# Output projection of a cross attention moved, batch by batch, into the norm of the routing behind it

## The chip, the cores and the metric

The kernel runs on one core of a Trainium2 chip. The metric is the device time of one launch in microseconds (us), the median over its runs. The core has five engines that run their own instruction streams and meet at semaphores: TensorE (PE in the profile: matrix products, which only write PSUM; PEld are its weight loads), VectorE (DVE), ScalarE (ACT), GpSimd (POOL) and SyncE (SP), which here only issues transfers (DMA).

## The reference

An audio tower of two layers over 8 batches of 4096 tokens of width 128. Sixteen tokens of each block of 128 are chosen, which leaves 8 batches of 512 (`h`); what follows adds to `h` four times:

```
h = select(x)
h = h + retention(layernorm(h))
h = h + top-1 of 8 experts(layernorm(h))
h = h + cross_attention(layernorm(h), video)
h = h + top-2 of 8 experts(layernorm(h))
```

The part that matters is the end of the cross attention and the beginning of the last line. The attention has 2 heads of 64, 128 videos of 64 frames; it takes the mean over the videos and then projects:

```
attn = attn.mean(axis=0)
return attn @ Wo.T + bo
```

The last line norms each token (mean and variance over its 128 values), makes 8 logits of it with `router_w`, takes the two best experts, sorts the tokens by expert, sends them through the expert layers and adds the two results, weighted, to `h`.

## The kernel before

The 4096 chosen tokens lie in SBUF as `hidden`, 128 partitions by 32 tiles (G) of 128 values; four tiles (TB) make one batch, and B is 8. All weights are float32. The program is a row of stages (blocks). Each block gives every engine its own code, and a barrier of all engines stands between two blocks. Inside a block the order on an engine is the order in which the code is written; there is no planner. Buffers are taken from SBUF and PSUM when a block's context opens and given back when it closes.

The stages around the change:

- The attention (L1646 to L1865) leaves its sums in two tiles that each hold one head (`head_sums`). Its last operation is a copy by ScalarE (L1813).
- The output projection (L1868 to L1920) is a block by itself, in loops over the batches. GpSimd adds the bias `bo` to the rows of `hidden` (L1879). ScalarE copies the two heads' sums of a batch into `stage`, a ring of two (L1890). TensorE multiplies them by `wo2`: four tiles by two sides, eight products of 128 columns for a batch (L1907; the profile has two records for each) into `psY`, a ring of two PSUM banks. VectorE adds `psY` to `hidden` (L1920).
- The second routing (`route_and_mix` with `top` 2, L985) begins with a norm, batch by batch. VectorE takes the statistics of four tiles (L208), normalises the batch before (L217), then makes mean and variance (L223) and the variance plus epsilon (L226) of the new one. GpSimd makes the reciprocal root (L157). TensorE turns the four normalised tiles (L1097, transposes), ScalarE copies them out of PSUM (L1078), and TensorE makes the 8 logits of each token (L1105, products of 8 columns), one batch behind. When all logits are there, VectorE adds the router's bias (L1145) and goes on with the choice of experts, which ends in the tables that the mixing stage reads.
- SyncE issues the loads of the second expert layer's weights at the start of that block (L1051 to L1060): the router first, on whose arrival TensorE waits (L1089) before its first instruction.

`LayerNorm.batches` (L201) writes VectorE's part. Its loop runs one turn more than there are batches, so that the normalising of batch b-1 stands in the turn of batch b, behind the statistics of b:

```
for b in range(B + 1):
    if b < B:
        ... bn_stats of batch b
    if b > 0:
        dve.wait_ge(self.root_ready, b)
        ... normalise batch b - 1, then_inc(ready)
    if b < B:
        ... bn_aggr and square of batch b
```

`K.values` and `K.keys` are the attention's values and keys (8192 and 16384 numbers a partition). They are kept to the end of the kernel, although nothing reads them behind the attention.

Of the kernel before, what the change touches and what calls it, by code (L numbers as in the profile page):

```python
# [20 lines left out]
ALU = mybir.AluOpType  # L21
# [163 lines left out]
class LayerNorm:  # L185
# [15 lines left out]
    def batches(self, dve, hidden, rows, ready, ring=B, used=None, landed=None, aside=None):  # L201

        for b in range(B + 1):
            if b < B:
                if landed:
                    dve.wait_ge(landed[b], 16 * TB)
                for g in range(b * TB, (b + 1) * TB):
                    dve.bn_stats(self.stats[:, g, :], hidden[:, g, :]).then_inc(self.steps, 1)  # L208
# [776 lines left out]
def route_and_mix(nc, a, K, top, out=None):  # L985
# [10 lines left out]
    with ExitStack() as ctx:  # L996
# [14 lines left out]
        with ExitStack() as inner:  # L1011
            sbr, psr, _ = allocators(nc, inner, phase + "route")
            norm = LayerNorm(nc, inner, phase + "norm")
            normed = sbr("normed", [P, G, width])
            router = sbr("router", [P, E])
            router_bias = sbr("router_bias", [P, E])
            normT = sbr("normT", [P, 2, L])
# [17 lines left out]
            lane_hot, tile_token = sbr("lane_hot", [P, HOTS, PART, P], F32R), sbr("tile_token", [P, HOTS, PART, tiles], F32R)  # L1035
# [3 lines left out]
            psC, psN = psr("psC", [P, 512]), psr("psN", [P, 512])  # L1039
# [8 lines left out]
            with nc.Block() as block:  # L1048
# [34 lines left out]
                @block.gpsimd  # L1083
                def _(pool):
                    norm.roots(pool, K)

                @block.tensor
                def _(pe):
# [32 lines left out]
                    for g in range(G):  # L1121
                        mm = pe.matmul(psN[:, 0:E], all_ones[:], picks[:, g, :], start=(g == 0), stop=(g == G - 1))
# [12 lines left out]
                def _(dve):  # L1135
# [6 lines left out]
                    norm.batches(dve, K.hidden, normed, norm_ready)  # L1142
# [34 lines left out]
                    steps.then(dve.tensor_tensor(many[:], psN[:, 0:E, None].to_broadcast([P, E, G]),  # L1177
# [50 lines left out]
        with ExitStack() as inner:  # L1228
# [7 lines left out]
            w1_tile = sbe("w1_tile", [P, W1S, F])  # L1236
# [240 lines left out]
        with ExitStack() as inner:  # L1477
            sbb, _, _ = allocators(nc, inner, phase + "back")
            back = sbb("back", [P, top, G, D])
# [30 lines left out]
def cross_attention(nc, a, K):  # L1510
# [16 lines left out]
    with ExitStack() as ctx:  # L1527
# [340 lines left out]
        with ExitStack() as inner:  # L1868
            sbo, pso, _ = allocators(nc, inner, "crossout")
            psY = pso("psY", [P, 2, L])  # L1870
            stage = sbo("stage", [P, 2, H1, 2, L // 2])
            bias_added, out_ready, out_added, staged = sem("bias_added"), sem("out_ready"), sem("out_added"), sem("staged")
            with nc.Block() as block:
                @block.gpsimd
                def _(pool):
                    pool.wait_ge(out_bias_in, 16)
                    with pool.Fori(0, B) as b:
                        rows = K.hidden[:, ds(b * TB, TB), :]
                        pool.tensor_tensor(rows, rows, bo_all[:, None, :].to_broadcast([P, TB, D]), ALU.add).then_inc(bias_added, 1)  # L1879

                @block.scalar
                def _(act):
                    with act.Fori(0, B // 2) as it:
                        for s in range(2):
                            b = it * 2 + s


                            act.wait_ge(out_ready, b + 1)
                            for h in range(H1):
                                ins = act.activation(stage[:, s, h].rearrange("p side r -> p (side r)"), head_sums[h][:, ds(b * L, L)], ACT.Copy)  # L1890
                            ins.then_inc(staged, 1)

                @block.tensor
                def _(pe):

                    pe.nop().then_inc(out_ready, 2)
                    with pe.Fori(0, B // 2) as it:
                        for s in range(2):
                            b = it * 2 + s
# [3 lines left out]
                            for i in range(TB):  # L1903
                                h, m = i // (TB // H1), i % (TB // H1)
                                for side in range(2):

                                    mm = pe.matmul(psY[:, s, i * D:(i + 1) * D], stage[:, s, h, side, m * P:(m + 1) * P], K.wo2[:, side, :],  # L1907
                                                   start=(side == 0), stop=(side == 1), skip_group_check=True)
                            mm.then_inc(out_ready, 1)

                @block.vector
                def _(dve):
                    dve.nop().then_inc(out_added, 2)
                    with dve.Fori(0, B // 2) as it:
                        for s in range(2):
                            b = it * 2 + s
                            dve.wait_ge(bias_added, b + 1)
# [36 lines left out]
```

## Time and profile before

| what | us |
|---|---|
| median of 3 runs (2577.09 to 2588.21) | 2585.72 |
| profiled execution | 2583.01 |
| its span | 2581.2 |
| TensorE busy in the span | 2170.3 (84%) |
| VectorE busy | 2060.5 (80%) |
| ScalarE busy | 1820.6 (71%) |
| GpSimd busy | 1548.5 (60%) |

Most of the span, from 460 to 2205 us or so, is the attention, in which all four engines are busy; the shares above are its shares. The stage of the change is short and lies behind it: the projection from 2210.35 to 2228.66 and the norm of the second routing from 2229.01 to 2256.67. It has to be read from its own rows: which instruction starts when, and in brackets how long the engine had been idle and who ended that. The granted clock (PEclk) is the share of TensorE's full 2.4 GHz that it had in a stretch; it shows two levels, 1.00 and 0.50 (1.2 GHz), and a value between them for a stretch that holds a change.

### The profile page before, as it was taken

To read this page: it belongs to the slowest core of one execution; us is meant where nothing else is said; L and a number is where in the kernel's file an instruction comes from. 1 tells how busy PE (TensorE), PEld (TensorE's weight loads), DVE (VectorE), ACT (ScalarE), POOL (GpSimd) and SP (SyncE) were. 2 spreads that over 40 slices of the span, in tenths; PEclk is the share of its full clock that TensorE was granted. 3 is DMA by queue.
4 is the path that set the end of the run, shared out by engine and by line. 5 is a ranking of instruction groups with operands and counts; after the bars stand their busy time and mean duration, and the time that the engine had idled before them with its cause. 6 is when DMAs were issued, how large, how long until landed. Compare 5 with 4: busy or idle time off the path is not lost. (4 is left out here: it accounts for less than half of the span.)

```text
span 2581.2 us, 49526 instructions
## 1 busy us (share of the span) xinstructions
PE 2170.3 (84%) x12119; PEld 1489.3 (58%) x12120; DVE 2060.5 (80%) x3589; ACT 1820.6 (71%) x6048; POOL 1548.5 (60%) x1693
## 2 busy tenths in 40 slices
PE   4567097673899999999999999999999999757773
PEld 2333076663566666666666666666666666657673
DVE  5843987304899999999999999999999999564444
ACT  2234253232799999999999999999999999315552
POOL 2643712363577777777777777777777777415553
PEclk9855597796899999999999999999999999768987
DMA  6410002342000000000000000000000000234345
GB/s 215 141 23 0 0 1 75 92 123 64 1 1 0 1 1 0 0 0 0 0 0 0 0 0 0 0 0 0 0 0 0 0 0 0 58 86 116 116 115 140
DMA packets 79678, 88.30 MB, mean 34 GB/s; under 512 B 22656, under 2 KB 56448, under 8 KB 77568
## 3 DMA queue, kind: packets, MB, share of 16 engines
q1 hardware_dynamic: 61184, 66.12, 8.7%
q0 software_dynamic: 8192, 16.87, 2.5%
q10 hardware_dynamic: 10240, 4.59, 0.7%
q8 instruction: 26, 0.43, 0.1%
q14 instruction: 36, 0.29, 0.0%
HBM read 73.87 MB, written 13.68 MB: 34 GB/s over the span
## 5 line engine op out<-in xcount | busy, mean ns | idle before, releaser
L1847 POOL TENSOR_TENSOR attend_weights<-attend_weights,attend_scales 128x512 f32<-128x512 f32 x1024 | 1046.4, 1043 | 438.8 <-DVE attend_scales L1759 438.8
L1736 DVE TENSOR_REDUCE attend_maxima<-attend_psL 128x16 fp32r<-128x1024 f32 x512 | 621.4, 1214 | 3.5 <-PE attend_psL L1658 3.5
L1807 ACT ACTIVATE attend_turned<-attend_psT 128x512 f32<-128x512 f32 x1024 | 549.4, 591 | 4.8 <-PE attend_psT L1677 4.7
L1753 DVE TENSOR_REDUCE attend_sums<-attend_weights 128x12 f32<-128x768 f32 (+1 forms) x512 | 551.0, 1076 | 0.4 <-ACT attend_weights L1790 0.3
L1677 PE MATMUL attend_psT<-consts,attend_weights 128*128 128x128 f32 x4096 | 532.5, 273 | 2.3 <-POOL attend_weights L1847 0.9
L1677 PEld LDWEIGHTS attend_psT<-consts,attend_weights 128*128 128x128 f32 x4096 | 475.9, 140 | 54.8 <-POOL attend_weights L1847 8.9
L1690 PE MATMUL attend_psA<-attend_turned,attend_chunk_values 128*64 128x512 f32 x2048 | 496.5, 606 | 0.8 <-ACT attend_turned L1807 0.8
L1657 PE MATMUL attend_psL<-keys,attend_q_high 128*128 (+1 forms) x1024 | 468.2, 457 | 6.6 <-ACT attend_weights L1801 4.7
L1658 PE MATMUL attend_psL<-keys,attend_q_low 128*128 (+1 forms) x1024 | 406.6, 397 | 0.0
L1793 ACT ACTIVATE attend_weights<-attend_weights 128x512 f32<-128x512 f32 x512 | 323.6, 632 | 77.9 <-DVE attend_weights L1746 77.6
L1746 DVE TENSOR_TENSOR attend_weights<-attend_psL,attend_maxima 128x512 f32<-128x512 f32 x512 | 338.4, 661 | 31.1 <-issue 0.2
L1657 PEld LDWEIGHTS attend_psL<-keys,attend_q_high 128*128 128x128 f32 x1024 | 192.3, 188 | 280.4 <-issue 205.3
L1799 ACT ACTIVATE attend_weights<-attend_psL,attend_maxima 128x64 f32<-128x64 f32 x1024 | 307.7, 314 | 11.7 <-DVE attend_maxima L1736 11.7
L1801 ACT ACTIVATE attend_weights<-attend_psL,attend_maxima 128x64 f32<-128x64 f32 x1024 | 240.4, 339 | 0.0
L1690 PEld LDWEIGHTS attend_psA<-attend_turned,attend_chunk_values 128*64 128x64 f32 x2048 | 124.2, 136 | 190.7 <-issue 190.7
L1799 ACT ACTIVATION_READ_ACCUMULATOR attend_weights<-attend_psL,attend_maxima 128x1 f32 x1024 | 209.4, 204 | 0.0
L1658 PEld LDWEIGHTS attend_psL<-keys,attend_q_low 128*128 128x128 f32 x1024 | 194.4, 190 | 17.9 <-issue 3.6
L1287 POOL DMA_INDIRECT moe2mix_rows<-normed,moe_source x72 | 69.8, 970 | 132.6 <-DVE moe2mix_scale L1439 68.8
L1790 ACT ACTIVATE attend_weights<-attend_psL 128x512 f32<-128x512 f32 x256 | 148.9, 582 | 0.4 <-PE attend_psL L1667 0.4
L1377 ACT ACTIVATE moe2mix_hidT<-moe2mix_psH,moe_b 128x128 f32<-128x128 f32 x288 | 82.7, 381 | 65.0 <-remote 45.1
L1433 DVE TENSOR_TENSOR moe2mix_result<-moe2mix_psY,moe_b 128x128 f32<-128x128 f32 x72 | 21.0, 291 | 114.9 <-PE moe2mix_psY L1336 58.6
L1430 DVE TENSOR_TENSOR moe1mix_result<-moe1mix_psY,moe_b 128x128 f32<-128x128 f32 x40 | 11.5, 292 | 114.5 <-PE moe1mix_psY L1331 71.4
(320 smaller groups left out, 2923.9 us busy)
## 6 DMA issues: line engine op xcount, KB each, us to landing
moe2mix_w_tile<-in_L_ffn_w_dram SPq DMA_DIRECT2D x72, 256.0 KB
select_xbuf<-in_x_dram SPq DMA_DIRECT2D x16, 1024.0 KB, 4.8
moe1mix_w_tile<-in_L_ffn_W_dram SPq DMA_DIRECT2D x40, 256.0 KB
select_emb<-L_attn_video_embeds_dram ACTq DMA_DIRECT2D x16, 256.0 KB, 3.1
moe2back_back<-result SPq DMA_DIRECT2D x8, 512.0 KB, 7.2
normed<-moe2route_normed SPq DMA_DIRECT2D x4, 520.0 KB, 8.2
normed<-moe1route_normed SPq DMA_DIRECT2D x4, 512.0 KB, 4.0
moe1back_back<-result SPq DMA_DIRECT2D x4, 512.0 KB, 6.1
```

Of the source, the lines that this page charges most:

```text
L1657: pe.matmul(psL[:, j, :], q_high[h][:, tile], K.keys[:, ds(key, KC)], start=True, stop=False, skip_group_check=True)
L1658: pe.matmul(psL[:, j, :], q_low[h][:, tile], K.keys[:, ds(key, KC)], start=False, stop=(SHIFTED_BY[j] != "TensorE"), skip_group_check=True ...
L1677: mm = pe.matmul(psT[:, j % 2, k * P:(k + 1) * P], weights[:, 4 * parity + j, k * P:(k + 1) * P], ident, is_transpose=True, start=(k == 0) ...
L1690: mm = pe.matmul(psA[part, :], chunk_values[:, parity, k, :], turned[:, parity, k, :], start=(first and k < 2), stop=(k >= SUB - 2), skip_ ...
L1736: dve.tensor_reduce(maxima[:, both, :].rearrange("p j v -> p (j v)"), psL[:, both, :].rearrange("p j (v f) -> p (j v) f", f=FR), X, ALU.ma ...
L1746: dve.tensor_tensor(videos(weights[:, 4 * parity + j, :]), videos(psL[:, j, :]), maxima[:, j, :, None].bitcast(F32).to_broadcast([P, VC, F ...
L1753: dve.tensor_reduce(sums[:].rearrange("p j v -> p (j v)")[:, left], weights[:].rearrange("p j (v f) -> p (j v) f", f=FR)[:, left], X, ALU. ...
L1793: act.activation(into, into, ACT.Exp).then_inc(exped, 1)
L1799: ins = act.activation(into[:, video], psL[:, j, video], ACT.Exp, bias=shift, accum_out=sums[:, 4 * parity + j, v:v + 1])
L1801: ins = act.activation(into[:, video], psL[:, j, video], ACT.Exp, bias=shift)
L1807: act.activation(turned[:, parity, :, j * P:(j + 1) * P], psT[:, j % 2, :].rearrange("p (k q) -> p k q", k=SUB), ACT.Copy).then_inc(turned ...
L1847: pool.tensor_tensor(w, w, scales[:, s, :, None].to_broadcast([P, VC, FR]), ALU.mult).then_inc(normalised, 1)
```

## The change

The block of the output projection is gone. Its four parts become the class `CrossOut`, whose pieces are called from within the second routing's block: the bias from GpSimd's code, the copies into `stage` from ScalarE's, the products from TensorE's and the additions, through a new argument `complete` of `LayerNorm.batches`, from VectorE's. The second routing now runs inside the attention's context, because it reads `head_sums`. To have room, its larger buffers (normalised rows, `stage`, the turned rows, later the first expert weights and the rows read back) are laid over `K.values`, and the one-hot tables over `K.keys`; the order listings and the profile then name them `values` and `keys`. The counts of the experts (`psN`) move into the bank of the ranks (`psC`), which frees a bank of PSUM for `psY`.

```diff
-    def batches(self, dve, hidden, rows, ready, ring=B, used=None, landed=None, aside=None):
+    def batches(self, dve, hidden, rows, ready, ring=B, used=None, landed=None, aside=None, complete=None):
 
         for b in range(B + 1):
             if b < B:
+                if complete:
+                    complete(b)
...
+class CrossOut:
...
+    def add_bias(self, pool, b):
+        if b == 0:
+            pool.wait_ge(self.bias_in, 16)
+        rows = self.K.hidden[:, b * TB:(b + 1) * TB, :]
+        pool.tensor_tensor(rows, rows, self.bias[:, None, :].to_broadcast([P, TB, D]), ALU.add).then_inc(self.bias_added, 1)
+
+    def put(self, act, b):
+        if b >= 2:
+
+            act.wait_ge(self.out_ready, b - 1)
+        for h in range(H1):
+            ins = act.activation(self.stage[:, b % 2, h].rearrange("p side r -> p (side r)"), self.head_sums[h][:, b * L:(b + 1) * L], ACT.Copy)
+        ins.then_inc(self.staged, 1)
+
+    def project(self, pe, b):
+        pe.wait_ge(self.staged, b + 1)
+        if b >= 2:
+
+            pe.wait_ge(self.out_added, b - 1)
+        for i in range(TB):
+            h, m = i // (TB // H1), i % (TB // H1)
+            for side in range(2):
+                mm = pe.matmul(self.psY[:, b % 2, i * D:(i + 1) * D], self.stage[:, b % 2, h, side, m * P:(m + 1) * P], self.K.wo2[:, side, :],
+                               start=(side == 0), stop=(side == 1), skip_group_check=True)
+        mm.then_inc(self.out_ready, 1)
+
+    def add(self, dve, b):
+        dve.wait_ge(self.bias_added, b + 1)
+        dve.wait_ge(self.out_ready, b + 1)
+        rows = self.K.hidden[:, b * TB:(b + 1) * TB, :].rearrange("p i d -> p (i d)")
+        dve.tensor_tensor(rows, rows, self.psY[:, b % 2, :], ALU.add).then_inc(self.out_added, 1)
+        dve.wait_ge(self.out_added, b + 1)
...
-            normed = sbr("normed", [P, G, width])
+            normed = (free_values(K)[:, 0:G * width].rearrange("p (g w) -> p g w", g=G) if heads
+                      else sbr("normed", [P, G, width]))
...
-            psC, psN = psr("psC", [P, 512]), psr("psN", [P, 512])
+            psC = psr("psC", [P, 512])
+            psN = psC[:, G * E:G * E + E]
+            lead = CrossOut(nc, inner, K, *heads) if heads else None
...
                 def _(act):
                     act.nop().then_inc(normT_copied, 2)
+                    if lead:
+                        lead.put(act, 0)
+                        lead.put(act, 1)
                     for b in range(B):
+                        if lead and b + 2 < B:
+                            lead.put(act, b + 2)
                         act.wait_ge(normT_ready, b + 1)
...
-                    norm.roots(pool, K)
+                    if lead:
+                        for b in range(3):
+                            lead.add_bias(pool, b)
+                    for b in range(B):
+                        norm.roots(pool, K, b, b + 1)
+                        if lead and b + 3 < B:
+                            lead.add_bias(pool, b + 3)
...
+                    if lead:
+                        lead.project(pe, 0)
+                        lead.project(pe, 1)
                     turn_rows(0)
                     for b in range(1, B):
+                        if lead and b + 1 < B:
+                            lead.project(pe, b + 1)
                         turn_rows(b)
                         rate(b - 1)
                     rate(B - 1)
...
-                    norm.batches(dve, K.hidden, normed, norm_ready)
+                    norm.batches(dve, K.hidden, normed, norm_ready, complete=(lambda b: lead.add(dve, b)) if lead else None)
...
-            w1_tile = sbe("w1_tile", [P, W1S, F])
+            w1_tile = free_values(K)[:, 0:W1S * F].rearrange("p (s f) -> p s f", s=W1S) if heads else sbe("w1_tile", [P, W1S, F])
...
-                            act.wait_ge(out_ready, b + 1)
-                            for h in range(H1):
...
-                            pe.wait_ge(staged, b + 1)
...
-                            pe.wait_ge(out_added, b + 1)
...
-                            dve.wait_ge(bias_added, b + 1)
-                            dve.wait_ge(out_ready, b + 3)
...
+        route_and_mix(nc, a, K, 2, out, (head_sums, bo_all, out_bias_in))
...
-        cross_attention(nc, a, K)
-        route_and_mix(nc, a, K, 2, out)
+        cross_attention(nc, a, K, out)
```

On TensorE, between the attention's last product and the routing's ratings, the program had this order before. The projection is a loop of two batches a turn (the two rows of `crossout_psY`); the turnings write `psT`, the ratings `psR`:

```order
1163 L1907 MATMUL crossout_psY<-wo,crossout_stage 128x128 x8
1164 L1900 REGISTER_ALU
1165 L1907 MATMUL crossout_psY<-wo,crossout_stage 128x128 x8
1166 L1897 REGISTER_ALU
1167 L1897 COMPARE_AND_BRANCH
1168 L1873 UNCONDITIONAL_BRANCH
1169 L1087 UNCONDITIONAL_BRANCH
1170 L1097 MATMUL moe2route_psT<-consts,moe2route_normed 128x128 x8
1171 L1105 MATMUL moe2route_psR<-moe2route_router,moe2route_normT 128x8 x4
1172 L1097 MATMUL moe2route_psT<-consts,moe2route_normed 128x128 x4
1173 L1105 MATMUL moe2route_psR<-moe2route_router,moe2route_normT 128x8 x4
```

All products of the projection stood ahead of all turnings. In the changed program TensorE has, from the same place on (`values` is now the stage, the normalised rows and the turned rows):

```order
1161 L1024 MATMUL crossout_psY<-wo,values 128x128 x16
1162 L1168 MATMUL moe2route_psT<-consts,values 128x128 x4
1163 L1024 MATMUL crossout_psY<-wo,values 128x128 x8
1164 L1168 MATMUL moe2route_psT<-consts,values 128x128 x4
1165 L1176 MATMUL moe2route_psR<-moe2route_router,values 128x8 x4
1166 L1024 MATMUL crossout_psY<-wo,values 128x128 x8
1167 L1168 MATMUL moe2route_psT<-consts,values 128x128 x4
1168 L1176 MATMUL moe2route_psR<-moe2route_router,values 128x8 x4
1169 L1024 MATMUL crossout_psY<-wo,values 128x128 x8
```

The products of batches 0 and 1 still stand ahead; those of batch 2 have moved behind the turning of batch 0, those of batch 3 behind the turning of batch 1 and the rating of batch 0, and so on.

On VectorE, two batches of the norm before:

```order
1091 L208 BN_STATS moe2norm_stats<-hidden 128x6 x4
1092 L217 TENSOR_SCALAR moe2route_normed<-hidden,moe2norm_mv,moe2norm_root 128x128 x4
1093 L223 BN_AGGR moe2norm_mv<-moe2norm_stats 128x2 x4
1094 L226 TENSOR_SCALAR moe2norm_square<-moe2norm_mv 128x4
1095 L208 BN_STATS moe2norm_stats<-hidden 128x6 x4
```

and the same place in the changed program (`values` is the normalised rows):

```order
1079 L1032 TENSOR_TENSOR hidden<-hidden,crossout_psY 128x512
1080 L210 BN_STATS moe2norm_stats<-hidden 128x6 x4
1081 L219 TENSOR_SCALAR values<-hidden,moe2norm_mv,moe2norm_root 128x128 x4
1082 L225 BN_AGGR moe2norm_mv<-moe2norm_stats 128x2 x4
1083 L228 TENSOR_SCALAR moe2norm_square<-moe2norm_mv 128x4
1084 L1032 TENSOR_TENSOR hidden<-hidden,crossout_psY 128x512
```

The addition of batch b has moved in ahead of its statistics, and so ahead of the normalising of batch b-1.

## Rows read from the trace of the kernel before

**Rows 1.** Chain that ended last: start us, us, what; its first piece.
```profile
2558.23 0.05 issue
```

**Rows 2.** Timeline, ScalarE: start us, us, engine line op out<-in xcount, idle before.
```profile
2209.26 0.60 ACT L1813 ACTIVATE cross_mixedT<-attend_psA 128x512 f32<-128x512 f32 x1 [2.12 <-PE attend_psA L1690]
2210.42 0.63 ACT L1890 ACTIVATE crossout_stage<-cross_normT 128x512 f32 x1 [0.57 <-PEq L1896]
```

**Rows 3.** Timeline, VectorE, from the projection to the logits.
```profile
2215.41 0.69 DVE L1920 TENSOR_TENSOR hidden<-hidden,crossout_psY 128x512 f32 x1 [14.75 <-POOL hidden L1879]
2217.26 0.69 DVE L1920 TENSOR_TENSOR hidden<-hidden,crossout_psY 128x512 f32 x1 [1.16 <-PE crossout_psY L1907]
...
2227.97 0.69 DVE L1920 TENSOR_TENSOR hidden<-hidden,crossout_psY 128x512 f32 x1 [1.10 <-PE crossout_psY L1907]
...
2233.46 0.86 DVE L208 BATCH_NORM_STATS2 moe2norm_stats<-hidden 128x6 f32<-128x128 f32 x4
...
2235.70 0.38 DVE L223 BATCH_NORM_AGGREGATE moe2norm_mv<-moe2norm_stats 128x2 f32<-128x6 f32 x4
2236.11 0.17 DVE L226 TENSOR_SCALAR moe2norm_square<-moe2norm_mv 128x4 f32<-128x4 f32 x1
2236.19 0.86 DVE L208 BATCH_NORM_STATS2 moe2norm_stats<-hidden 128x6 f32<-128x128 f32 x4
2237.41 1.12 DVE L217 TENSOR_SCALAR moe2route_normed<-hidden,moe2norm_mv,moe2norm_root 128x128 f32<-128x128 f32 x4 [0.35 <-POOL moe2norm_root L157]
...
2256.67 0.42 DVE L1145 TENSOR_TENSOR moe2route_logits<-moe2route_psR,moe2route_router_bias 128x256 f32<-128x256 f32 x1 [4.50 <-PE moe2route_psR L1105]
```

**Rows 4.** Timeline, TensorE, attention's end, projection and norm.
```profile
2205.36 1.09 PE L1677 MATMUL attend_psT<-consts,attend_weights 128*128 128x128 f32 x8
...
2211.62 16.19 PE L1907 MATMUL crossout_psY<-wo,crossout_stage 128*128 128x128 f32 x128 [2.40 <-ACT crossout_stage L1890]
...
2238.58 1.12 PE L1097 MATMUL moe2route_psT<-consts,moe2route_normed 128*128 128x128 f32 x4
2239.49 1.72 PE L1105 MATMUL moe2route_psR<-moe2route_router,moe2route_normT 128*128 128x8 f32 x8
2241.31 1.12 PE L1097 MATMUL moe2route_psT<-consts,moe2route_normed 128*128 128x128 f32 x4
...
2249.50 1.11 PE L1097 MATMUL moe2route_psT<-consts,moe2route_normed 128*128 128x128 f32 x4
...
2252.23 1.11 PE L1097 MATMUL moe2route_psT<-consts,moe2route_normed 128*128 128x128 f32 x4
```

**Rows 5.** Stretches: length; PE, PEld, DVE, ACT, POOL busy; PEclk, DMA share, GB/s.
```profile
2212.00:2213.00 1.00, 1.00 (x7) 1.00 (x6) 0.00 (x0) 0.61 (x2) 1.00 (x2) 0.50 0.00 0
...
2215.00:2216.00 1.00, 1.00 (x10) 1.00 (x9) 0.59 (x1) 0.63 (x2) 1.00 (x2) 0.88 0.00 0
...
2230.00:2232.00 2.00, 0.00 (x0) 0.00 (x0) 1.57 (x12) 0.00 (x0) 1.02 (x1) 1.00 0.47 179
...
2240.00:2248.00 8.00, 7.68 (x37) 7.40 (x37) 7.04 (x39) 1.60 (x4) 2.83 (x4) 0.50 0.59 102
```

**Rows 6.** Timeline, GpSimd: bias of all batches, root of one.
```profile
2210.35 9.90 POOL L1879 TENSOR_TENSOR hidden<-hidden,cross_bo_all 128x512 f32 x8 [4.82 <-SPq L1873]
...
2236.36 1.01 POOL L157 TENSOR_TENSOR moe2norm_root<-moe2norm_square,consts 128x4 f32<-128x4 f32 x1 [1.72 <-DVE moe2norm_square L226]
```

**Rows 7.** Stretches of the expert stage, columns as in Rows 5.
```profile
2340.00:2342.00 2.00, 0.60 (x3) 0.30 (x2) 0.90 (x5) 1.20 (x6) 0.00 (x0) 0.88 0.06 18
2342.00:2344.00 2.00, 1.37 (x7) 1.37 (x8) 1.33 (x5) 2.00 (x10) 1.53 (x2) 0.50 0.75 183
...
2348.00:2350.00 2.00, 2.00 (x19) 2.00 (x18) 1.59 (x8) 1.40 (x6) 0.73 (x1) 0.91 0.10 37
```

**Rows 8.** Timeline, SyncE's queue: issue of the router's load.
```profile
2228.93 0.35 SPq L1051 DMA_DIRECT2D moe2route_router<-in_L_ffn_router_w_dram  x1
```

**Rows 9.** DMA issues by line: KB each, median us to landing.
```profile
moe2route_router<-in_L_ffn_router_w_dram SPq DMA_DIRECT2D x1, 4.0 KB, 1.6
```

More of the change, by code:

```diff
@@ L982, in retention, with free_values, __init__, route_and_mix @@
         clear_semaphores(nc, s_const, y_added)
-def route_and_mix(nc, a, K, top, out=None):
+def free_values(K):
+    return K.values[:].rearrange("p h k e -> p (h k e)")
+class CrossOut:
+    def __init__(self, nc, ctx, K, head_sums, bias, bias_in):
+        sb, ps, sem = allocators(nc, ctx, "crossout")
+        self.K, self.head_sums, self.bias, self.bias_in = K, head_sums, bias, bias_in
+        self.psY = ps("psY", [P, 2, L])
+        self.stage = free_values(K)[:, G * ROW[2]:G * ROW[2] + 2 * H1 * L].rearrange("p (s h side r) -> p s h side r", s=2, h=H1, side=2)
+        self.bias_added, self.out_ready, self.out_added, self.staged = sem("bias_added"), sem("out_ready"), sem("out_added"), sem("staged")
+    def add_bias(self, pool, b):
[25 more added lines that the diff above has]
+        dve.wait_ge(self.out_added, b + 1)
+def route_and_mix(nc, a, K, top, out=None, heads=None):
     last = top == 2
@@ L1034, in route_and_mix @@
             tile_of, lane_of = sbr("tile_of", [P, top * G]), sbr("lane_of", [P, top * G])
-            lane_hot, tile_token = sbr("lane_hot", [P, HOTS, PART, P], F32R), sbr("tile_token", [P, HOTS, PART, tiles], F32R)
+            if heads:
+                free = HOTS * PART * P
+                lane_hot = K.keys[:, 0:free].rearrange("p (h j l) -> p h j l", h=HOTS, j=PART)
+                tile_token = K.keys[:, free:free + HOTS * PART * tiles].rearrange("p (h j t) -> p h j t", h=HOTS, j=PART)
+            else:
+                lane_hot, tile_token = sbr("lane_hot", [P, HOTS, PART, P], F32R), sbr("tile_token", [P, HOTS, PART, tiles], F32R)
             token1, filled = sbr("token1", [P, tiles]), sbr("filled", [P, tiles])
@@ L1121, in _ @@
                     for g in range(G):
-                        mm = pe.matmul(psN[:, 0:E], all_ones[:], picks[:, g, :], start=(g == 0), stop=(g == G - 1))
+                        mm = pe.matmul(psN, all_ones[:], picks[:, g, :], start=(g == 0), stop=(g == G - 1), skip_group_check=True)
                     mm.then_inc(ranks_ready, 1)
@@ L1175, in _ @@
                     dve.wait_ge(ranks_ready, 1)
-                    steps.then(dve.tensor_tensor(many[:], psN[:, 0:E, None].to_broadcast([P, E, G]),
+                    steps.then(dve.tensor_tensor(many[:], psN[:, :, None].to_broadcast([P, E, G]),
                                                  K.const("tiles128")[:, None, :].to_broadcast([P, E, G]), ALU.is_gt))
@@ L1478, in route_and_mix @@
             sbb, _, _ = allocators(nc, inner, phase + "back")
-            back = sbb("back", [P, top, G, D])
+            back = free_values(K)[:, 0:top * G * D].rearrange("p (k g d) -> p k g d", k=top, g=G) if heads else sbb("back", [P, top, G, D])
             back_in, added, stored = [sem(f"back_in{q}") for q in range(4)], sem("added"), sem("stored")
@@ L1507, in _, with cross_attention @@
                             dve.wait_ge(added, q * top + k + 1)
-def cross_attention(nc, a, K):
+def cross_attention(nc, a, K, out):
     with ExitStack() as ctx:
@@ L1865, in _ @@
                     steps_of(pool, step)
[L1868 to L1885, printed above, removed]
-                            act.wait_ge(out_ready, b + 1)
-                            for h in range(H1):
[L1890 to L1899, printed above, removed]
-                            pe.wait_ge(staged, b + 1)
-                            pe.wait_ge(out_added, b + 1)
[L1903 to L1916, printed above, removed]
-                            dve.wait_ge(bias_added, b + 1)
-                            dve.wait_ge(out_ready, b + 3)
-                            rows = K.hidden[:, ds(b * TB, TB), :].rearrange("p i d -> p (i d)")
-                            dve.tensor_tensor(rows, rows, psY[:, s, :], ALU.add).then_inc(out_added, 1)
```

3 lines of the change are left out of this document (2 added, 1 removed).

## The prediction

> **What bounds the kernel now.** I read the timeline of each engine from the end of the attention to the first logits of the second routing, then the table of stretches for the granted clock. The chain that ended last covers only the last 23 us, the read-back of the results [rows 1], and says nothing of this place; but every stage stands behind the one ahead of it, so a shift of the routing moves the whole end by the same amount, as long as no stage behind it had slack. Of the kernel's 2583.01 us (profiled execution; span 2581.2) the change rebuilds only what lies between the last ScalarE copy of the attention, which ends at 2209.86 [rows 2], and VectorE's logits at 2256.67 [rows 3]: 46.8 us. The forecast is the shift of that second point. The profiled execution stands 2.7 us under the median of the three runs, 2585.72, which themselves range over 11 us.
>
> In these 46.8 us two things follow each other. First the output projection: 128 matmul records from 2211.62 over 16.19 us, eight batches of 16 records [rows 4]; VectorE's additions follow each other in 1.85 us from the first to the second and in 1.79 us on average over the last six steps (2217.26 to 2227.97) [rows 3]. Then the norm: VectorE takes 2.73 us a batch (statistics at 2233.46 and 2236.19 [rows 3]; the same step parts TensorE's turnings at 2238.58 and 2241.31 [rows 4]). There its normalising waits 0.35 us for GpSimd's root [rows 3], and TensorE, at half clock, is busy 7.68 of 8.00 us [rows 5]: a turning (four transposes) 0.91 us, from 2238.58 to 2239.49, and a rating (8-column products) 1.82 us, from 2239.49 to 2241.31 [rows 4].
>
> **The change part by part.** Removed: one stage with its entry and exit, and all 8 separate projection steps. Added to the norm, per batch: on GpSimd one addition of the bias (9.90 us for eight, 1.24 each [rows 6]), on ScalarE two stage copies, on TensorE one projection burst, on VectorE one addition (0.69, with its wait for itself 0.74).
>
> What decides is the order on two engines. VectorE normalises batch b-1 only after it has added batch b, and that addition waits for burst b. TensorE has burst b+1 behind the turning of batch b-1, which waits for normalised b-1. From batch 2 on, the two thus wait for each other in turn, and one cycle is a sum, not a maximum:
>
> turning + rating + burst + addition + statistics + normalising.
>
> VectorE's share: addition 0.74, statistics 0.86 and normalising 1.12 [rows 3], with two handovers of 0.05 (normalising ended at 2238.53, the turning started at 2238.58 [rows 3, 4]): 2.8 us. The 0.35 us wait for the root goes, since the root (1.01 us [rows 6]) is long done when the burst ends; it is worth 2.5 us over eight batches if the cycle were VectorE's, and nothing here. GpSimd's 1.24 + 1.01 us a batch, ScalarE's two copies (about 0.6 each [rows 2]) and its copy of the turned rows lie under the other engines, the stage copies a whole cycle ahead of their burst; if that cover went they would cost 1.2 us a cycle (a rival below).
>
> TensorE's share hangs on the clock. A burst took 1.79 us at clock 1.00 and 3.6 to 3.7 us at 0.50: the first started at 2211.62 [rows 4] and was added at 2215.41 [rows 3], and the clock went from 0.50 to 0.88 in 2215 to 2216 [rows 5]. At 0.50 (1.2 GHz) the cycle is 0.91 + 1.82 + 3.6 + 2.8 = 9.1 us. At 1.00 (2.4 GHz) turning is about 0.5 (eight transposes in 1.09 us in the attention [rows 4]), rating about 0.9 (no row at full clock; the half of 1.82 by the burst's ratio, an estimate, and no less than the turning and no more than 1.82), the burst 1.8: 6.0 us. So each cycle lies between 6.0 and 9.1.
>
> Which level? The clock fell from 1.00 to 0.50 around 2212 after 2.40 us without a matmul [rows 4, 5], and in the expert stage at 2342 after a stretch in which TensorE was busy 0.60 of 2.00 us; it came back only near 2348, after some 5 us of nearly unbroken matmuls [rows 7]. Turnings and ratings alone, 96% busy, left it at 0.50 for all of 2240 to 2248 [rows 5]. In the new cycle at full clock there are 2.8 us without TensorE and 1.4 us of turning and rating around 1.8 us of burst, and at half clock the burst is 3.6 us with 5.5 us of those between. That looks like the stretches in which the clock fell and not like those that raised it, so I take 0.50 for every cycle but the first, and the middle of both for that one.
>
> The Trainium skill (TensorE: Matmul & The Clock Gate, section HAM oscillation — how this bites in real kernels) tells of a loop in which each burst of matmuls is followed by a wait, so that TensorE is back at the lower clock whenever the next burst starts. By it alone all six cycles would be at 0.50, which makes the sum 23.6 instead of 22.5; the trace agrees with it at 2212, after 2.40 us [rows 4, 5].
>
> The sum, in the places of the profile. The router's load is now issued at the start of this stage, 0.3 us after the barrier, about 2210.2, and lands 1.6 us later [rows 8, 9], so TensorE starts at 2211.9 instead of 2211.62. Burst 0 at half clock ends at 2215.6, burst 1 at 2217.4. With VectorE's 2.8 batch 0 is normalised at 2220.2. The first cycle has no rating: between 5.1 and 7.3, I take 6.2. Five full cycles of 9.1: 45.5. Batch 6 is normalised at 2271.9; batch 7 needs 0.41 + 0.17 + 1.1 for its root + 1.12 + handovers, 2.9: 2274.8. From the last turning to the logits before took 4.44 us (2252.23 to 2256.67 [rows 3, 4]), the same after: 2279.2. That is 22.5 later than 2256.67: 2583.0 + 22.5 = 2605.5, so 2606.
>
> Edits with one answer: normalised rows, stage, turned rows, expert weights and read-back lie in the values' place, the one-hot tables in the keys', and the counts share a bank with the ranks. These are the same instructions of the same shapes behind the same barriers; no row shows a place making an operation faster or slower, so I bound them by 2 us to either side (less than the 11 us between the runs) and take 0. The weight loads are issued 18 us sooner; nothing in this stage waits for them, and the mixing starts tens of us later, so no gain. That they run beside the bursts costs at most what it cost VectorE before: the batches at 2238.58 to 2241.31 (loads running, DMA share 0.59 still in 2240 to 2248 [rows 5]) and at 2249.50 to 2252.23 [rows 4] take the same 2.73, so 0.
>
> **The rivals.**
> 1. The clock holds through the cycles. For it: after the last burst before, at about 2227.8, it still held 1.00 through 2230 to 2232 with TensorE idle [rows 5], longer than the 2.8 us of a cycle. Then 2220.2 + 5.1 + 5 x 6.0 + 2.9 + 2.4 (tail at full clock) = 2260.6, +3.9, so 2587. Against it: 2212, fallen after 2.40 us. The Trainium skill (same page, section Why this matters for your kernels) would have the clock stay up as long as there are no long idle gaps between bursts; if 2.8 us counts as short, it is this case.
> 2. The clock rises and falls from cycle to cycle, half of the five at 6.0: 22.5 - 7.8 = +14.7, so 2598. For it: the burst at half clock is 3.6 us long, about what raised the clock at 2215.
> 3. The faster side: the burst is not held by the turning ahead of it. Then TensorE has 0.5 + 0.9 + 1.8 = 3.2 us a batch at full clock and VectorE 0.74 + 2.73 - 0.35 = 3.1; from 2215.6, eight of these less the 1.1 us of normalising that the first lacks, then the last root (1.1) and normalising (1.1): 2241.7, and with the tail of 4.44 the logits at 2246.2: -10.5, so 2572.5. It decides from the point where burst b+1 is ahead of turning b-1 on TensorE, and the rows of the order show it behind.
> 4. ScalarE's stage copies enter the cycle (they wait for a burst and stand around the copy of the turned rows): 1.2 x 6 = +7, so 2613. Against it: in its order the copies of batch b+2 come ahead of the copy of turned batch b.
>
> **How the numbers follow.** Chances: forecast 0.67 (own range 2600 to 2611), rival 1 0.10, rival 2 0.13, rival 3 0.04, rival 4 0.06. The range 2592 to 2613 leaves out rivals 1 and 3 and the edge of the others. 0.5% is 13 us, about what a measurement of this kernel can tell from no change; from 2585.72 slower starts at 2598.7. Slower: 0.67 + 0.06 + half of rival 2 = 0.79. Faster: half of rival 3 with the runs' spread, 0.03. Within 0.5%: the rest, 0.18.
>
> **What would show it.** On VectorE each addition idle for several us on the burst, and in TensorE's rows a turning idle on normalising in every batch, with some 9 us between turnings; the granted clock near 0.50 from 2220 on; the logits some 69 us after the attention's last copy instead of 46.8. Additions about 3.1 us apart would make the forecast wrong in its order, additions 6.0 apart in its clock. A shift behind the logits would be a cost that I took as 0.

## The result and the profile after

The changed kernel takes 2599.83 us (median of 10 runs, 2593.37 to 2607.64) against 2584.68 us for the kernel before (10 runs on the same chip): a ratio of 1.0062, 95% interval 1.0046 to 1.0078, which is 16.0 us more (11.9 to 20.2). The forecast was 2606, range 2592 to 2613. Runs of each kernel fall into two groups about 8 us apart (2577 to 2579 and 2583 to 2588 before, 2593 to 2597 and 2602 to 2608 after), of which the later holds eight of the ten runs before but only five of the ten after, so that the means differ by 17.5 us within the earlier group and 19.0 within the later, and not by 16.0. Whole times of single executions (the profiled ones took 2583.01 before and 2595.8, span 2593.9, after) therefore compare badly, and below I compare the *stretch*: from the end of attention's last ScalarE copy to the start of VectorE's logits. Before it was 46.81 us [rows 2, 3].

Timeline of the changed kernel, first ScalarE, then VectorE (start us, us, engine, line, operation, out<-in, idle before and what ended it):
```profile
2202.15 0.60 ACT L1889 ACTIVATE cross_mixedT<-attend_psA 128x512 f32<-128x512 f32 x1 [2.12 <-PE attend_psA L1766]
...
2210.61 0.69 DVE L1032 TENSOR_TENSOR hidden<-hidden,crossout_psY 128x512 f32<-128x512 f32 x1
2212.12 1.77 DVE L219 TENSOR_SCALAR values<-hidden,moe2norm_mv,moe2norm_root 128x128 f32<-128x128 f32 x4
2217.71 0.69 DVE L1032 TENSOR_TENSOR hidden<-hidden,crossout_psY 128x512 f32<-128x512 f32 x1 [3.33 <-PE crossout_psY L1024]
...
2251.65 0.69 DVE L1032 TENSOR_TENSOR hidden<-hidden,crossout_psY 128x512 f32<-128x512 f32 x1 [5.76 <-PE crossout_psY L1024]
2260.66 0.69 DVE L1032 TENSOR_TENSOR hidden<-hidden,crossout_psY 128x512 f32<-128x512 f32 x1 [5.90 <-PE crossout_psY L1024]
...
2270.49 0.42 DVE L1221 TENSOR_TENSOR moe2route_logits<-moe2route_psR,moe2route_router_bias 128x256 f32<-128x256 f32 x1 [4.49 <-PE moe2route_psR L1176]
```
The stretch is now 2270.49 - 2202.75 = 67.74 us, 20.9 us more. Behind the logits 323.4 us are left of the span, against 324.5 before: the loss is not there. Attention ended 7.1 us earlier in this execution than in that of before; the stretch leaves that out.

Where before each addition but the first waited 1.10 to 1.16 us for its burst (the products of one batch) [rows 3], each from the third on now waits 3.33 to 5.90. The other half of the ring is in TensorE's timeline, of which these are the first turning and five of the six that follow a burst, with the work between two pairs of them:
```profile
2213.94 0.66 PE L1168 MATMUL moe2route_psT<-consts,values 128*128 128x128 f32 x4 [3.78 <-DVE values L219]
...
2220.38 0.66 PE L1168 MATMUL moe2route_psT<-consts,values 128*128 128x128 f32 x4 [2.77 <-DVE values L219]
2220.87 0.96 PE L1176 MATMUL moe2route_psR<-moe2route_router,values 128*128 128x8 f32 x8
2221.68 3.66 PE L1024 MATMUL crossout_psY<-wo,values 128*128 128x128 f32 x16
2228.11 0.72 PE L1168 MATMUL moe2route_psT<-consts,values 128*128 128x128 f32 x4 [2.77 <-DVE values L219]
...
2245.45 0.97 PE L1168 MATMUL moe2route_psT<-consts,values 128*128 128x128 f32 x4 [2.77 <-DVE values L219]
...
2254.32 1.11 PE L1168 MATMUL moe2route_psT<-consts,values 128*128 128x128 f32 x4 [2.77 <-DVE values L219]
2255.23 1.71 PE L1176 MATMUL moe2route_psR<-moe2route_router,values 128*128 128x8 f32 x8
2256.79 3.76 PE L1024 MATMUL crossout_psY<-wo,values 128*128 128x128 f32 x16
2263.33 1.11 PE L1168 MATMUL moe2route_psT<-consts,values 128*128 128x128 f32 x4 [2.77 <-DVE values L219]
```
VectorE waits for the burst, TensorE waits for the normalised batch, each in every cycle, and VectorE's share is 2.77 us in all six. The last cycle shown, from 2254.32 to 2263.33, is 9.01 us.

The stretches from one turning to the next, and four shorter ones for the clock (length; busy time of PE, PEld, DVE, ACT, POOL; PEclk; DMA share, GB/s):
```profile
2213.94:2220.38 6.44, 3.66 (x21) 3.37 (x21) 3.04 (x16) 1.63 (x3) 2.26 (x2) 0.74 0.67 143
2220.38:2228.11 7.73, 4.96 (x28) 4.70 (x28) 3.02 (x16) 1.63 (x3) 2.27 (x2) 0.78 0.10 1
2228.11:2236.74 8.63, 5.85 (x28) 5.56 (x29) 3.04 (x16) 1.63 (x3) 2.26 (x2) 0.53 0.00 1
2236.74:2245.45 8.71, 5.94 (x28) 5.75 (x28) 3.03 (x16) 1.63 (x3) 2.26 (x2) 0.68 0.01 3
2245.45:2254.32 8.87, 6.09 (x28) 5.80 (x29) 3.04 (x16) 1.63 (x3) 1.02 (x1) 0.51 0.00 0
2254.32:2263.33 9.01, 6.24 (x29) 5.94 (x29) 3.04 (x16) 0.60 (x1) 1.01 (x1) 0.50 0.00 0
...
2222.00:2224.00 2.00, 2.00 (x11) 2.00 (x11) 0.00 (x0) 0.70 (x2) 1.16 (x1) 0.50 0.00 0
2226.00:2228.00 2.00, 0.00 (x0) 0.00 (x0) 1.97 (x10) 0.00 (x0) 0.00 (x0) 1.00 0.00 0
2229.00:2242.00 13.00, 10.23 (x48) 9.93 (x48) 3.03 (x14) 3.14 (x6) 4.15 (x4) 0.50 0.01 2
2243.00:2244.00 1.00, 0.00 (x0) 0.00 (x0) 0.96 (x4) 0.00 (x0) 0.00 (x0) 1.00 0.00 0
```
In each of the first six rows PE's and DVE's busy times add up to the length within 0.3 us: the two engines work in turn. The clock of the cycles is 0.50 to 0.78, and where it is 1.00 in the short stretches TensorE has nothing to do: 0.00 busy at 2226 and at 2243. Of the work itself, little caught the high clock: above all the turning and the rating at 2220, with 0.66 and 0.96 us.

### The profile page after: what moved, and what is told of

It reads as the page before. It is cut to its first block and busy times, and to the rows that moved or that the text cites. A ratio compares the mean times of both kernels' runs of the same rounds, so it can differ in the third digit from the quotient of the medians.

```text
span 2593.9 us, 49411 instructions
## 1 busy us (share of the span) xinstructions
PE 2180.5 (84%) x12119; PEld 1502.5 (58%) x12120; DVE 2060.9 (79%) x3589; ACT 1819.8 (70%) x6048; POOL 1548.5 (60%) x1693
```

## The experiments

All seven kernels are made from the changed one. The stretch is read from one profiled execution of each, and the clock in it is that execution's; the ratio is that of the runs to those of the kernel before on the same chip.

| kernel | stretch, us | against 46.81 | ratio (95% interval) |
|---|---|---|---|
| changed kernel | 67.74 | +20.9 | 1.0062 (1.0046 to 1.0078) |
| bursts apart from the norm | 46.14 | -0.7 | 0.9997 (0.9983 to 1.0012) |
| TensorE kept busy | 53.48 | +6.7 | 1.0025 (1.0009 to 1.0041) |
| normalising first | 49.12 | +2.3 | 1.0011 (0.9995 to 1.0027) |
| burst two batches ahead | 39.19 | -7.6 | 0.9968 (0.9953 to 0.9982) |
| and bias early | 35.75 | -11.1 | 0.9959 (0.9945 to 0.9974) |
| and 19 fill-in products | 35.04 | -11.8 | 0.9949 (0.9930 to 0.9968) |
| and 10 of them | 32.06 | -14.8 | 0.9939 (0.9917 to 0.9961) |

The ratios, of some 2580 us, and the stretches tell the same for every kernel; for the changed one the interval's upper end is 0.7 us short of the stretch. The last four kernels are faster than the one before; among themselves their intervals overlap, so that their order rests on the stretches alone. Behind the logits the nine executions have 323.4 to 327.2 us left; all issue the mixing's first load 45 us behind the logits, so the spread is that of the stages from there on, and what makes it is not shown. Of the run times that were expected (in us, below), five were missed: medians of 2588.94 with TensorE kept busy, 2568.06 with the burst two batches ahead, and 2572.19, 2567.61 and 2572.31 for the last three.

**Is it the order or the places?** Bursts, additions, bias and stage copies of all batches stand ahead of the norm again, in the changed kernel's block and places:
```
-  lead.project(pe, 0); lead.project(pe, 1); turn_rows(0)
+  for b in range(B): lead.project(pe, b)
+  turn_rows(0)
...
-  norm.batches(..., complete=lambda b: lead.add(dve, b))
+  for b in range(B): lead.add(dve, b)
+  norm.batches(...)
```


> The changed kernel's places in memory and its merged code, but with the order of before: all eight bursts, additions, bias additions and stage copies ahead of the norm, which then runs for all batches. Own theory (the places, the shared bank and the merging cost nothing, the order costs all): the stretch from attention's last ScalarE copy to the logits is 46-48 us as before (46.8), and the run is 2582-2588 us, that is, the same as before within 0.2 per cent. Rival A (the new places cost): the stretch or the part behind the logits stays 3 us or more above before's 46.8 and 324.5. Rival B (the new places gain something, the freed turning buffers for instance, which the order hides): the stretch comes out 3 us or more below 46.8.

VectorE's rows of this kernel, the last two additions and the logits (attention's last copy ended at 2208.81):
```profile
2225.10 0.69 DVE L1032 TENSOR_TENSOR hidden<-hidden,crossout_psY 128x512 f32<-128x512 f32 x1 [1.10 <-PE crossout_psY L1024]
2226.88 0.69 DVE L1032 TENSOR_TENSOR hidden<-hidden,crossout_psY 128x512 f32<-128x512 f32 x1 [1.10 <-PE crossout_psY L1024]
...
2254.95 0.42 DVE L1217 TENSOR_TENSOR moe2route_logits<-moe2route_psR,moe2route_router_bias 128x256 f32<-128x256 f32 x1 [4.49 <-PE moe2route_psR L1171]
```
The wait is back to the 1.10 of before [rows 3], the stretch to 46.14 us. The new places, the shared bank and the missing barrier between the two stages are worth 0.7 us between them; all of the changed kernel's loss is the order's.

**How much of it is the clock?** The changed order, with nine products more after each burst from the third on, so that TensorE doesn't stand still:
```
   lead.project(pe, b + 1)
+  for n in range(9):
+      pe.matmul(psI[:, n % 2, :], K.ident_r[:], K.keys[:, 0:512], start=True, stop=True, ...)
   turn_rows(b)
```


> The changed kernel in its own order, with nine more 512-column products after each burst from the third on (identity times keys into a PSUM tile that is free there; their results are not used), so that TensorE has work in the 2.8 us in which it waits for the normalised batch. Theory that the clock makes the ring's turns long (9.0 us at 0.50 against 6.0 at 1.00): with TensorE never idle the clock stays at 1.00, nine products take 9 x 0.22 = 2.0 us and hide in the gap, a turn takes 6.0-6.4 us, the stretch from attention's last copy to the logits falls from 67.7 to 49-53 us and the run to 2580-2588. Rival (the length lies in the order and the clock adds little, or the clock doesn't rise for such work): at 0.50 nine products take 9 x 0.43 = 3.9 us, 1.1 us more than the gap, and the stretch grows by up to 6 x 1.1 to 72-75 us, the run to 2604-2608.

One cycle in TensorE's timeline, and a stretch of four cycles (columns as above):
```profile
2238.41 0.66 PE L1168 MATMUL moe2route_psT<-consts,values 128*128 128x128 f32 x4 [0.67 <-DVE values L219]
2238.91 0.96 PE L1178 MATMUL moe2route_psR<-moe2route_router,values 128*128 128x8 f32 x8
2239.72 2.03 PE L1024 MATMUL crossout_psY<-wo,values 128*128 128x128 f32 x16
2241.51 2.34 PE L1190 MATMUL moe2route_psI<-keys,ident_r 128*128 128x512 f32 x9
2244.52 0.65 PE L1168 MATMUL moe2route_psT<-consts,values 128*128 128x128 f32 x4 [0.68 <-DVE values L219]
...
2232.00:2256.00 24.00, 21.67 (x148) 18.73 (x148) 11.69 (x55) 5.50 (x10) 6.55 (x6) 1.00 0.01 1
```
The clock holds 1.00 and the cycle is 6.11 us instead of 9.01. More work on TensorE makes the stretch 14.3 us shorter. What is left, 6.7 us over before, goes with the ring itself: at full clock each addition in these cycles still waits 3.01 us for its burst. The stretch is 0.5 us over the expected band, the run 0.9.

**Open the ring on TensorE's side.** Burst b+2 instead of b+1 goes ahead of turning b, and ScalarE makes its stage copies one batch earlier to suit (its lines are left out here):
```
   lead.project(pe, 0); lead.project(pe, 1)
+  lead.project(pe, 2)
   turn_rows(0)
   for b in range(1, B):
-      if b + 1 < B: lead.project(pe, b + 1)
+      if b + 2 < B: lead.project(pe, b + 2)
```


> This kernel is the changed one with TensorE's order alone moved: burst b+2 (the projection products of batch b+2), not burst b+1, goes ahead of turning b, and ScalarE makes its stage copies one batch earlier to suit. Own theory (the cost is the serial ring normalise b-1 -> turn b-1 -> rate -> burst b+1 -> add b+1 -> normalise b, closed by TensorE's order): the ring is opened, so a batch takes the larger of VectorE's own sum (0.74 + 0.86 + 1.12 plus gaps, about 3.1 us) and TensorE's own (about 3.2 us at a clock of 1.00, about 6.3 at 0.50). The stretch from the end of attention's last ScalarE copy to the logits, 67.7 us in the changed kernel, comes down to 36-38 us if the clock stays up and to 58 at most if it stays low; the run is 2570-2577 us if it stays up, 2590 at most if not. The long idle times ahead of the additions, 5.5-5.9 us each, shrink below 1 us at the high clock. Rival A (what costs is the new place in memory, the merged code or the shared PSUM bank, not the order): the stretch stays at 66-69 us and the run at 2597-2603. Rival B (GpSimd's roots and bias additions set the pace): the stretch stays above 60 us at either clock and the additions go on waiting.

GpSimd's bias addition and the normalising beside it: the first of its four instructions alone, then the four of a batch with and of one without an addition beside them; last a stretch (columns as above):
```profile
2214.82 1.27 POOL L1006 TENSOR_TENSOR hidden<-hidden,cross_bo_all 128x512 f32<-128x512 f32 x1
...
2215.17 1.01 DVE L219 TENSOR_SCALAR values<-hidden,moe2norm_mv,moe2norm_root 128x128 f32<-128x128 f32 x1
...
2226.24 1.78 DVE L219 TENSOR_SCALAR values<-hidden,moe2norm_mv,moe2norm_root 128x128 f32<-128x128 f32 x4
2229.94 1.10 DVE L219 TENSOR_SCALAR values<-hidden,moe2norm_mv,moe2norm_root 128x128 f32<-128x128 f32 x4
...
2218.00:2235.00 17.00, 14.75 (x129) 14.20 (x128) 16.28 (x70) 6.21 (x12) 8.65 (x9) 1.00 0.08 2
```
No addition but the first waits any more, the clock stays at 1.00 from 2218 to 2235, and with a stretch of 39.19 us the kernel is faster than before. VectorE is busy 16.28 of these 17 us and now sets the pace. The same instructions, one burst and its stage copies earlier in their engines' order, have a stretch 28.5 us shorter than in the changed kernel. It fell short of the expected 36 to 38: VectorE's step was 3.69 us, not 3.1, since normalising takes 1.78 us in each batch in which GpSimd adds a bias meanwhile. The first of its instructions stands from 2215.17 to 2216.18, until GpSimd's (2214.82 + 1.27 = 2216.09) is done; the other three go on at their usual pace.

**Open it on VectorE's side.** Batch b-1 is normalised ahead of the addition of batch b:
```
   for b in range(B + 1):
+      if b > 0: normalise(b - 1)
       if b < B: complete(b); statistics(b)
-      if b > 0: normalise(b - 1)
```


> The changed kernel with VectorE's order alone moved: it normalises batch b-1 ahead of the addition of batch b, not behind it. That opens the same ring on VectorE's side, and lays bare the wait for GpSimd's root of batch b-1 that the addition covered. Own theory: VectorE's step becomes addition 0.74 + statistics 0.86 + wait for the root 1.1-1.5 + normalising 1.12 = about 4.0-4.5 us, TensorE's own sum stays 3.2 us (clock 1.00) to 6.3 (0.50), and since TensorE gets batch b-1 without waiting for burst b, turning b-1 and burst b+1 run behind each other with little idle time between. The stretch comes out at 44 us (clock high) to 58 us (low), the run at 2577-2591. Rival (the order on either engine is not what costs): 66-69 us and 2597-2603.

VectorE's rows of two batches:
```profile
2215.75 2.06 DVE L207 TENSOR_SCALAR values<-hidden,moe2norm_mv,moe2norm_root 128x128 f32<-128x128 f32 x4 [1.13 <-POOL moe2norm_root L157]
2217.72 0.67 DVE L1038 TENSOR_TENSOR hidden<-hidden,crossout_psY 128x512 f32<-128x512 f32 x1
...
2221.06 2.05 DVE L207 TENSOR_SCALAR values<-hidden,moe2norm_mv,moe2norm_root 128x128 f32<-128x128 f32 x4 [1.14 <-POOL moe2norm_root L157]
```
The additions behind the first no longer wait for bursts, but for one that waits 0.76 us; the stretch falls to 49.12 us, within the band. So either half of the ring, opened, takes away most of the loss. VectorE's step is 5.31 us and not 4.0 to 4.5, for the reason just found: here the bias addition starts with the normalising, and costs it 0.95 us. The last step, which has no bias addition and no such wait, is 4.36 us (normalising at 2242.19 and 2246.55).

**Is it GpSimd's addition that stretches the normalising?** All eight bias additions go to the start of cross attention, where GpSimd idles, and VectorE's additions no longer wait for them:
```
+  pool.wait_ge(out_bias_in, 16)
+  for b in range(B): rows += bias        # K.hidden[:, b * TB:(b + 1) * TB, :], bo_all
   steps_of(pool, step)
...
-  lead.add_bias(pool, ...)               # in the routing's norm
```


> The kernel with the burst two batches ahead, and besides that GpSimd's eight bias additions moved to the start of cross attention, where GpSimd idles for 17.7 us; GpSimd then only makes roots in the second routing's norm. In the kernel with the burst two batches ahead VectorE set the pace, with 3.69 us a batch, and its normalising took 1.78 us as long as a bias addition of GpSimd ran beside it, 1.10 us in the two batches without one. Theory (GpSimd's addition beside it is what lengthens the normalising): all of them take 1.10-1.12 us, the step falls to 3.1-3.3 us, the stretch from attention's last ScalarE copy to the logits falls from 39.2 to 35.5-37.0 us and the run by 2-4 us to 2564-2566. Rival (the normalising is long for another reason, such as the weights' DMAs that land in the same stretch): it stays at 1.78 us, the stretch at 39 us and the run at 2568. A second rival, that the bias additions delay attention at their new place: the logits come no earlier, as attention ends up to 3 us later.

The additions at their new place, and normalising of the fourth batch:
```profile
637.67 9.85 POOL L1939 TENSOR_TENSOR hidden<-hidden,cross_bo_all 128x512 f32<-128x512 f32 x8 [3.33 <-SPq L1717]
...
2218.29 1.10 DVE L219 TENSOR_SCALAR values<-hidden,moe2norm_mv,moe2norm_root 128x128 f32<-128x128 f32 x4
```
All eight normalisings take 1.09 to 1.11 us, though the weights' DMAs run beside the first ones as they did (DMA share 1.04 to 1.06 from 2208 to 2214); the stretch is 35.75 us, as expected. The additions end at 647.52, ahead of GpSimd's first work in attention at 651.32, and from there to attention's last copy it takes 1548.88 us, against 1548.83 in the kernel with the burst two batches ahead: they cost nothing there.

**A version faster than both.** TensorE's wait for the router's weights goes behind the first three bursts, and products that fill TensorE's gaps behind the last burst:
```
-  pe.wait_ge(router_in, 16)
...
   lead.project(pe, 2)
+  pe.wait_ge(router_in, 16)
...
   if b + 2 < B: lead.project(pe, b + 2)
+  else: fill(6 if b == B - 2 else 10)
   turn_rows(b)
   rate(b - 1)
+  fill(3)                                # only ahead of the last rate
```


> As the kernel with the bias additions moved, with two edits more on TensorE: its wait for the router's weights stands behind the first three bursts, not ahead of them, and 19 products of 512 columns whose results are not used stand in the gaps behind the last burst (6 and 10 ahead of the last two turnings, 3 ahead of the last rating). Expected: burst 0 starts 0.4 us earlier; the clock stays at 1.00 through the last turning and rating, which take 0.66 and 0.96 us instead of 1.11 and 1.71 us, so that the logits come about 1.5-2.2 us earlier; together the stretch is 33-35 us and the run 2561-2564. Rival (the fill-in products delay the last turnings, or the clock falls all the same): the stretch is no shorter than that of the kernel with the bias additions moved, or up to 2 us longer.

TensorE's timeline at the end:
```profile
2231.28 2.57 PE L1168 MATMUL moe2route_psI<-keys,ident_r 128*128 128x512 f32 x10
2233.70 0.60 PE L1163 MATMUL moe2route_psT<-consts,values 128*128 128x128 f32 x4
2234.13 0.96 PE L1175 MATMUL moe2route_psR<-moe2route_router,values 128*128 128x8 f32 x8
2234.94 0.95 PE L1168 MATMUL moe2route_psI<-keys,ident_r 128*128 128x512 f32 x3
2235.73 0.95 PE L1175 MATMUL moe2route_psR<-moe2route_router,values 128*128 128x8 f32 x8
```
The clock holds to the end, and a rating takes 0.95 us. But batch 7 was normalised at 2232.65, so that the ten products held the last turning back until 1.05 us later, and the three the last rating by 0.8: they gave back most of what the clock gained, and the stretch is 35.04 us, 0.7 less than without them and at the upper edge of the 33 to 35 expected. Burst 0 started 1.57 us behind attention's last copy instead of 1.93. Hence the last kernel, with fill(6) and fill(4) and no third one:

> As the kernel with 19 fill-in products, with 10 of them: 6 ahead of the turning of batch 6, 4 ahead of that of batch 7, none ahead of the last rating. In the run with 19 the products held the last turning back by 1.06 us (batch 7 normalised at 2232.65, turning at 2233.70) and the last rating by 0.8 us (stage copy of the turned rows ended at about 2234.9, rating at 2235.73). Theory: both delays go and the clock stays at 1.00 to the last rating, so the stretch from attention's last ScalarE copy to the logits falls from 35.0 to 33.0-33.6 us and the run to 2560-2570, 1-2 us below that with 19. Rival (with fewer products the clock falls before the last rating): the last turning takes 1.11 and the ratings 3.42 us again, and the stretch is 35.0-35.5 us.

Its last rows on TensorE:
```profile
2239.35 1.17 PE L1168 MATMUL moe2route_psI<-keys,ident_r 128*128 128x512 f32 x4
2240.78 0.66 PE L1163 MATMUL moe2route_psT<-consts,values 128*128 128x128 f32 x4 [0.25 <-DVE values L219]
2241.27 1.91 PE L1175 MATMUL moe2route_psR<-moe2route_router,values 128*128 128x8 f32 x16
```
From batch 7 normalised to the logits it takes 2.56 us instead of 4.14, a gain of 1.58 (1.4 to 2.0 was expected). The other 1.4 us of its stretch is not the edit's, which leaves the code ahead of it as it was: in this execution the clock held 1.00 through the first bursts, which took 5.62 us instead of 7.25. The kernel is at 0.9939 of before, about 16 us less; the runs do not tell it from the one with 19 products.

## Why the prediction came out, and where its terms missed

The place and the mechanism held. The wait of an addition for its burst, that of a turning for its batch, and nothing behind the logits were all as told; moving one burst ahead removed all of the loss, and undoing the order alone did too. The forecast of the shift, 22.5 us, stands against 20.9 in the stretch and 16.0 (11.9 to 20.2) by the ratio. Term by term:

- *Start to batch 0 normalised:* 10.34 us behind attention's last copy by the sum, 11.14 measured. Burst 0 came as told (2.01 behind the copy, 2.04 told). This step failed in what it costed at nothing: GpSimd's bias addition was to lie under the other engines, and made the first normalising 1.77 us instead of 1.12. The rest is VectorE, still at batch 0's statistics when burst 1 was done.
- *First cycle:* 6.2 told, 6.44 measured.
- *Five cycles:* 45.5 told, 42.95 measured. The step that missed is "0.50 for every cycle but the first". The clock did rise, at the end of several bursts, and stayed high through the wait behind them: at 2220 turning and rating took 0.66 and 0.96 us, instead of 1.11 and 1.71 at 2254. But it fell again under the next burst, so that bursts took 3.47 to 3.76 us in all five cycles. That is rival 2's clock, and it was worth 2.1 us (against five cycles of 9.01) and not 7.8, since most of the high clock fell into the gap in which TensorE had nothing to do. Where a cycle had 0.50 throughout, it was 9.01 us (9.1 told, which makes the other 0.45 us); where it had 1.00, in the kernel kept busy, 6.11 (6.0 told).
- *Batch 7 and tail:* 2.9 and 4.4 told, 2.74 and 4.48 measured.
- *Places, bank, weights' loads:* taken as 0 within 2 us; -0.7 in the kernel with the bursts apart, and 323.4 against 324.5 us behind the logits.

Together 67.74 us instead of 69.34: the misses partly cancel, with 1.04 us too little in the first two terms and 2.55 too much in the five cycles.

Of the rivals, the first (clock at 1.00, +3.9 us) did not occur, and the kernel that forced it was at +6.7: its tail ran mostly at low clock (3.94 us instead of 2.4), and its start was 0.7 us longer than told, for the reason above. The third (the burst not held, -10.5) was priced with VectorE at 3.1 us a batch; the kernel with the burst two batches ahead came to -7.6 with 3.69 us, and reached -11.1 once GpSimd's addition was out of the way. The fourth did not occur: stage copies stood a cycle ahead of their bursts, as told.

By the Trainium skill (TensorE: Matmul & The Clock Gate, section HAM oscillation — how this bites in real kernels) a loop of bursts, each followed by a wait, starts every burst cold. The trace agrees in that the bursts of the five cycles took 3.47 to 3.76 us, against 1.79 at 1.00 in the kernel before; it does not agree in all rows, as the turning and rating at 2220 still ran at 1.00, and the burst behind them was at 0.50 from 2222 to 2224.

## What to carry to other kernels

When work is interleaved to overlap, write down for each engine what stands ahead of what, and follow the waits around: if they close to a ring, the step is the sum of the engines' shares, and the cure is one more batch of distance on one engine, not faster instructions. An engine that waits in such a ring can also lose its clock: here that was 14.3 of 20.9 us, two thirds of the loss, on an engine that looks under-used. And "hidden on an idle engine" has to be asked for GpSimd and VectorE together: an addition on GpSimd cost VectorE up to 0.95 us of the same stretch.

## What the runs showed of the hardware that I had not expected

A GpSimd addition of 1.27 us stops a normalising instruction of VectorE that starts within it until it has ended (1.01 us for one of four that take 1.10 together). The Trainium skill (SBUF — State Buffer, section SBUF: two separate sides) tells of a port pair that VectorE and GpSimd share under an exclusive lock, where the one that comes second is fully blocked; the first instruction's 1.01 us, ended 0.09 us after GpSimd's, agrees with that. Not all of VectorE's work is held: the four statistics ahead of it (from 2214.38), the last two of them beside the same addition, took 0.87 us, as much as those from 2229.14, which had none beside them.

The clock does not answer to one gap in one way. In all nine kernels TensorE had 2.20 to 2.73 us without a matmul ahead of burst 0. The clock fell to 0.50 in seven of them: 2.40 us in the kernel before, 2.65 in the changed one, and 2.20 to 2.73 in five others. It held 1.00 in two, that with normalising first (2.57 us) and that with 10 products (2.20 us), although it fell after 2.57 us in the kernel with the bias early and after 2.20 in that with 19 products. The prediction's one row on this [rows 4, 5] was no rule. What decides it these runs leave open.
